# A graph network of five attention passes: self loops per head, keys behind the node work, search by accumulating comparisons, joined row in a row of its own, first graph convolution begun by parts

**Profiler page.** One profiled execution on the slowest core, in us unless ns is written; L12 is line 12 of the kernel. 1 busy time (PEld: TensorE's weight loads), 2 busy tenths in 40 slices (PEclk: granted clock), 3 DMA queues, 4 the chain that ended last, 5 costly groups with the idle time before them and its releaser, 6 DMA issues. The chain is left out here.

```text
span 6295.2 us, 96272 instructions
## 1 busy us (share of the span) xinstructions
PE 4495.7 (71%) x20660; PEld 2925.5 (46%) x20660; DVE 4915.9 (78%) x8350; ACT 2747.7 (44%) x4598; POOL 4175.7 (66%) x4380
## 2 busy tenths in 40 slices
PE   2677777647777763688888758888884777777497
PEld 1455555325555542345455434544543455555265
DVE  5788888658888885699999859999993999999601
ACT  1577777637777773233333323333331333333200
POOL 3777777557777773677777577777774777777400
PEclk9778888768888895798998869899995888888699
DMA  6666666446666661577777557777772777777576
GB/s 227 147 170 167 172 173 168 125 91 167 168 173 167 171 171 55 134 188 180 186 185 179 154 119 182 182 186 184 185 177 48 198 196 200 196 198 197 139 260 214
DMA packets 1543470, 1066.91 MB, mean 169 GB/s; under 512 B 746802, under 2 KB 1360184, under 8 KB 1543344
## 3 DMA queue, kind: packets, MB, share of 16 engines
q1 hardware_dynamic: 1061660, 592.99, 34.5%
q0 software_dynamic: 140192, 282.81, 20.0%
q10 hardware_dynamic: 341492, 189.66, 10.2%
HBM read 686.65 MB, written 463.12 MB: 183 GB/s over the span
## 5 line engine op out<-in xcount | busy, mean ns | idle before, releaser
L572 POOL DMA_INDIRECT rows<-table,ix x4080 | 3885.7, 952 | 1250.1 <-issue 1216.4
L598 PEld LDWEIGHTS ps<-cst,rows 128*128 128x128 f32 x4896 | 755.4, 227 | 495.2 <-issue 495.2
L833 ACT ACTIVATE rows<-ps 128x512 f32<-128x512 f32 x1020 | 607.2, 595 | 851.3 <-PE ps L650 820.0
L816 ACT ACTIVATE arg<-dl 128x512 f32<-128x512 f32 x510 | 319.4, 626 | 1472.6 <-DVE dl L764 1423.7
L722 DVE TENSOR_TENSOR_SCAN ex<-fl,ex,ps 128x512 f32<-128x512 bf16 x510 | 647.7, 1270 | 387.4 <-PE ps L607 386.7
L598 PE MATMUL ps<-cst,rows 128*128 128x128 f32 x4896 | 834.1, 322 | 0.0
L757 DVE TENSOR_TENSOR_SCAN Nx<-ps,Nx,fl 128x512 f32<-128x512 f32 x510 | 648.4, 1271 | 0.0
L797 DVE TENSOR_TENSOR_SCAN num<-ps,num,pv 128x512 f32<-128x512 f32 x510 | 647.7, 1270 | 0.0
L791 DVE TENSOR_TENSOR_SCAN den<-ps,den,wt 128x512 f32<-128x512 f32 x510 | 639.4, 1254 | 0.0
L596 PE MATMUL ps<-cst,rows 128*128 128x128 f32 x1632 | 317.5, 354 | 428.7 <-DMA rows<-table,ix 427.0
L650 PE MATMUL ps<-cst,num 128*128 128x128 f32 x2040 | 558.6, 289 | 0.0
(11 more groups left out here) (266 smaller groups left out, 7758.4 us busy)
## 6 DMA issues: line engine op xcount, KB each, us to landing
ends<-rows ACTq DMA_DIRECT2D x612, 256.0 KB
fl<-flags SPq DMA_DIRECT2D x1020, 128.0 KB
xd<-spread SPq DMA_DIRECT2D x1020, 128.0 KB
counts<-M SPq DMA_DIRECT2D x610, 200.0 KB
ends<-rows SPq DMA_DIRECT2D x408, 256.0 KB
rows<-table,ix POOLq DMA_INDIRECT x4080
TT<-counts SPq DMA_DIRECT2D x12, 3200.0 KB, 11.0
rows<-counts SPq DMA_DIRECT2D x12, 3200.0 KB, 11.2
```

Source lines behind the costliest of these rows:

```text
L572: pool.indirect_dma_start(out=Gt[s][:, j, h, :], out_offset=None, in_=table[:, :], in_offset=on_axis0(ix[s][:, k:k + 1])) \
L598: last = pe.matmul(cols, rows, ident, start=False, stop=(j == J - 1))
L833: act.activation(O[s][:, :, 2 * k:2 * k + 2, :], pN[:, :].rearrange("p (j c f) -> p c j f", j=2, c=2), ACT.Copy) \
```

**Timings so far.**

- median of 3 runs: 6283.54 us (6283.33 to 6292.15)
- the profiled execution: its own time, its span: 6297.02 us, 6295.2 us
- VectorE busy: 4915.9 us (78%)
- TensorE busy: 4495.7 us (71%)
- GpSimd busy: 4175.7 us (66%)
- ScalarE busy: 2747.7 us (44%)
- mean granted TensorE clock: 0.837

**Computes.**

```python
def _gat_conv(x, src, dst, num_nodes, W, a_s, a_d, heads, out_ch):   # gat1: 4 heads of 16, gat2: 1 head of 64
    h = (x @ W).reshape(-1, heads, out_ch)
    e = alpha_s[src] + alpha_d[dst]          # one logit per edge and head; self loops were appended to the edges
    e = jnp.where(e > 0, e, NEG_SLOPE * e)
    m = jax.ops.segment_max(e, dst, num_segments=num_nodes)
    w = jnp.exp(e - m[dst])
    denom = jax.ops.segment_sum(w, dst, num_segments=num_nodes)
    alpha = w / (denom[dst] + 1e-16)
    return jax.ops.segment_sum(alpha[:, :, None] * h[src], dst, num_segments=num_nodes)
...
    score = jnp.sum(q[dst] * ke, axis=-1) / jnp.sqrt(...)    # tc1, tc2: one score per edge
    a = jnp.exp(score - smax[dst])
    alpha = a / denom[dst]
    out = jax.ops.segment_sum(alpha[:, None] * (v[src] + e), dst, num_segments=n_nodes) + x @ ws + bs
...
    e = jnp.exp(logits - seg_max[target])                    # pt: a logit for each of 64 features, with an edge MLP d
...
    def lgconv(h):                                           # gc1, gc2
        return jax.ops.segment_sum(h[row] * norm, col, num_segments=N)
    return (emb_0 + lgconv(emb_0) + lgconv(lgconv(emb_0))) / 3.0
```

**Change tried.**

- Self loops (gat1, gat2): maximum, exponent, sum and reciprocal are computed on one column per head (4 or 1) instead of on 64 features; the two weights then multiply the 64 features.
- tc1, tc2: the reciprocal is taken of one column of the 64 equal denominators. pt stays as it was.
- The keys for the counts are made behind the node work of gat2 instead of ahead of it; the pass of tc1 begins to gather when they are made.
- VectorE waits at the end of the gat passes for the last gelu and no longer for the stores of the edge MLP; SyncE waits for these stores ahead of tc1 instead of pt.
- The merged row is written to a row of its own behind `ends`, without waiting for the stores of the pass; GpSimd waits for the stores instead. Indices of that row are mapped in the setup by two more operations and an addition.
- The search in the setup compares and sums in one instruction per tile instead of two.
- In gc1 and gc2 the products of the first two chunks begin with each part of the features, alternating between the chunks; before, they began when all three parts were there.

```diff
@@ -114,7 +114,7 @@
         flags = dram("flags", [G, 2, 2 * W], bf16)
-        ends = dram("ends", [EP, 128])
+        ends = dram("ends", [EP + 1, 128])
         counts = dram("counts", [WINDOWS, 128, COLS])
@@ -389,8 +389,7 @@
                 mlp_scale(dve, kind, 0, m)
-            for q in range(U):
-                dve.wait_ge(sem(f"mlp_stored{q}"), 16 * (MG // U) * (order(kind) + 1))
+            dve.wait_ge(sem("mlp_gelus"), G * (order(kind) + 1))
@@ -559,6 +558,8 @@
             pool.wait_ge(sem("tables_written"), 16 * P * (order(kind) + 1))
+            if kind == "tc1":
+                pool.wait_ge(sem("keys_made"), KTILES)
@@ -863,11 +864,11 @@
             sp.wait_ge(sem("merged"), order(kind) + 1)
+            for h in range(2):
+                sp.dma_start(ends[EP, 64 * h:64 * h + 64].rearrange("(f a) -> f a", a=1),
+                             mw[:, 4 + h:5 + h]).then_inc(sem("row_merged"), 16)
             for s in range(U):
                 sp.wait_ge(sem(f"stored{s}"), 32 * (G // U) * (order(kind) + 1))
-            for h in range(2):
-                sp.dma_start(ends[S - 1, 64 * h:64 * h + 64].rearrange("(f a) -> f a", a=1),
-                             mw[:, 4 + h:5 + h]).then_inc(sem("row_merged"), 16)
@@ -890,6 +891,8 @@
+            for s in range(U):
+                pool.wait_ge(sem(f"stored{s}"), 32 * (G // U) * (order(kind) + 1))
             pool.wait_ge(sem("row_merged"), 16 * rows_merged(kind))
@@ -948,16 +951,29 @@
-            pe.wait_ge(sem(f"{kind}_features"), P)
-            for k, (w, n) in enumerate(chunks):
+            def products(k, r):
+                w, n = chunks[k]
+                m = chunk_count(kind, k)
+                rhs = blocks[(m - 1) % 2][0:NP, 0:COLS * n].rearrange("p (w t d) -> p w t d", w=n, t=NT)
+                for t in range(NT)[r]:
+                    last = pe.matmul(ps[(m - 1) % 2][0:64, 0:WN * n], SK[:, t, :], rhs[:, :, t, :],
+                                     start=t == 0, stop=t == NT - 1)
+                if t == NT - 1:
+                    last.then_inc(sem("counts_used"), 1)
+
+            for q in range(P):
+                pe.wait_ge(sem(f"{kind}_features"), q + 1)
+                for k in range(2):
+                    m = chunk_count(kind, k)
+                    if q == 0:
+                        pe.wait_ge(sem(f"counts_in{(m - 1) % 2}"), 16 * ((m + 1) // 2))
+                        need(pe, "sums_kept", m - 2)
+                    products(k, tiles(q))
+            for k in range(2, CHUNKS):
                 m = chunk_count(kind, k)
...
                 need(pe, "sums_kept", m - 2)
-                rhs = blocks[(m - 1) % 2][0:NP, 0:COLS * n].rearrange("p (w t d) -> p w t d", w=n, t=NT)
-                for t in range(NT):
-                    last = pe.matmul(ps[(m - 1) % 2][0:64, 0:WN * n], SK[:, t, :], rhs[:, :, t, :],
-                                     start=t == 0, stop=t == NT - 1)
-                last.then_inc(sem("counts_used"), 1)
+                products(k, slice(0, NT))
             pe.wait_ge(sem("sums_kept"), chunk_count(kind, CHUNKS - 1))
@@ -1066,44 +1082,55 @@
-        def divide(c, dve, q, out):
+        def divide(c, dve, kind, q, out):
             r = tiles(q)
+            if kind in ("tc1", "tc2"):
+                share = st1[0][:, r]
+                c(dve.reciprocal(share, R[:, r, 64]))
+                c(dve.tensor_tensor(share, share, has[:, r], ALU.mult))
+                c(dve.tensor_tensor(out, R[:, r, 0:64], bc(share), ALU.mult))
+                return
             c(dve.reciprocal(out, R[:, r, 64:128]))
...
+        def head_count(kind):
+            return 4 if kind == "gat1" else 1
+
         def add_self_loops(c, dve, kind, q):
-            r = tiles(q)
-            pairs = lambda t: t.rearrange("p t (i k) -> p t i k", k=2)
-            packed = pairs(R[:, r, 64:128])
-            own = pairs(TT[0:NP, r, 0:128])
-            logit, value = own[:, :, :, 0], own[:, :, :, 1]
-            s0, top, sk, h = tmp[0][:, r, :], tmp[1][:, r, :], SK[:, r, :], H[:, r, :]
-            c(dve.tensor_tensor(s0, logit, TT[0:NP, r, 128:192], ALU.add))
-            c(dve.scalar_tensor_tensor(flat(s0), flat(s0), 0.2, flat(s0), ALU.mult, ALU.max))
-
-            for k in range(2):
-                c(dve.tensor_tensor(pairs(sk)[:, :, :, k], packed[:, :, :, 1],
-                                    has[:, r].unsqueeze(2).to_broadcast([NP, PARTS[q][1], 32]), ALU.mult))
+            r, nt, nh = tiles(q), PARTS[q][1], head_count(kind)
+            part = tmp[1][:, r, :]
+            own_arg, run_arg, top, total = (part[:, :, nh * i:nh * i + nh] for i in range(4))
+            packed = R[:, r, 64:128].rearrange("p t (h f) -> p t h f", h=nh)
+            own = TT[0:NP, r, 0:128].rearrange("p t (h f k) -> p t h f k", h=nh, k=2)
+            target = TT[0:NP, r, 128:192].rearrange("p t (h f) -> p t h f", h=nh)
+            per_head = lambda t: t.unsqueeze(2).to_broadcast([NP, nt, nh])
+            per_row = lambda t: t.unsqueeze(3).to_broadcast([NP, nt, nh, 64 // nh])
+            by_head = lambda t: t.rearrange("p t (h f) -> p t h f", h=nh)
+            h, s0 = H[:, r, :], tmp[0][:, r, :]
+            c(dve.tensor_tensor(own_arg, own[:, :, :, 0, 0], target[:, :, :, 0], ALU.add))
+            c(dve.scalar_tensor_tensor(own_arg, own_arg, 0.2, own_arg, ALU.mult, ALU.max))
+
+            c(dve.tensor_tensor(run_arg, packed[:, :, :, 1], per_head(has[:, r]), ALU.mult))
             c(dve.tensor_scalar(st1[0][:, r], has[:, r], -1.0, BIG, ALU.add, ALU.mult))
-            c(dve.tensor_tensor(sk, sk, bc(st1[0][:, r]), ALU.add))
-            c(dve.tensor_tensor(top, sk, s0, ALU.max))
-            c(dve.tensor_tensor(s0, s0, top, ALU.subtract))
-            c(dve.tensor_tensor(sk, sk, top, ALU.subtract))
+            c(dve.tensor_tensor(run_arg, run_arg, per_head(st1[0][:, r]), ALU.add))
+            c(dve.tensor_tensor(top, run_arg, own_arg, ALU.max))
+            c(dve.tensor_tensor(own_arg, own_arg, top, ALU.subtract))
+            c(dve.tensor_tensor(run_arg, run_arg, top, ALU.subtract))
             dve.sem_inc(sem("loop_args"), 1)
-            dve.wait_ge(sem("loop_exps"), 2 * part_count(kind, q))
-
-            for k in range(2):
-                c(dve.tensor_tensor(pairs(h)[:, :, :, k], packed[:, :, :, 0], pairs(sk)[:, :, :, k], ALU.mult))
-            c(dve.scalar_tensor_tensor(flat(h), flat(h), 1e-16, flat(s0), ALU.add, ALU.add))
-            c(dve.reciprocal(h, h))
-
-            c(dve.tensor_tensor(sk, sk, R[:, r, 0:64], ALU.mult))
-            c(dve.tensor_tensor(s0, s0, value, ALU.mult))
-            c(dve.tensor_tensor(sk, sk, s0, ALU.add))
-            c(dve.tensor_tensor(h, h, sk, ALU.mult))
+            dve.wait_ge(sem("loop_exps"), part_count(kind, q))
+
+            c(dve.tensor_tensor(total, packed[:, :, :, 0], run_arg, ALU.mult))
+            c(dve.scalar_tensor_tensor(total, total, 1e-16, own_arg, ALU.add, ALU.add))
+            c(dve.reciprocal(total, total))
+            c(dve.tensor_tensor(run_arg, run_arg, total, ALU.mult))
+            c(dve.tensor_tensor(own_arg, own_arg, total, ALU.mult))
+
+            c(dve.tensor_tensor(by_head(h), by_head(R[:, r, 0:64]), per_row(run_arg), ALU.mult))
+            c(dve.tensor_tensor(by_head(s0), own[:, :, :, :, 1], per_row(own_arg), ALU.mult))
+            c(dve.tensor_tensor(h, h, s0, ALU.add))
@@ -1135,7 +1162,7 @@
             elif kind in ("tc1", "tc2"):
-                divide(c, dve, q, h)
+                divide(c, dve, kind, q, h)
                 c(dve.tensor_tensor(h, h, TT[0:NP, r, 192:256], ALU.add))
@@ -1167,8 +1194,8 @@
                 act.wait_ge(sem("loop_args"), part_count(kind, q))
-                for t in (tmp[0], SK):
-                    act.activation(t[:, r, :], t[:, r, :], ACT.Exp).then_inc(sem("loop_exps"), 1)
+                args = tmp[1][:, r, 0:2 * head_count(kind)]
+                act.activation(args, args, ACT.Exp).then_inc(sem("loop_exps"), 1)
             if kind == "gat1":
@@ -1324,8 +1351,8 @@
             for t in range(NT):
-                c(dve.tensor_scalar(less[:, 0:TILES], heads, nid[:, t:t + 1], None, ALU.is_lt))
-                c(dve.tensor_reduce(st1[0][:, t:t + 1], less[:, 0:TILES], AX, ALU.add))
+                c(dve.tensor_scalar(less[:, 0:TILES], heads, nid[:, t:t + 1], 0.0, ALU.is_lt, ALU.add,
+                                    accum_out=st1[0][:, t:t + 1]))
             c(dve.tensor_scalar(st1[0][:, :], st1[0][:, :], -1.0, 0.0, ALU.add, ALU.max))
@@ -1390,6 +1417,8 @@
             c(dve.tensor_tensor(t2[:, :], t2[:, :], in_b[:, :], ALU.mult))
+            c(dve.tensor_tensor(t1[:, :], t1[:, :], t2[:, :], ALU.add))
+            c(dve.tensor_scalar(t2[:, :], t1[:, :], float(S - 1), float(EP - S + 1), ALU.is_equal, ALU.mult))
             c(dve.tensor_tensor(t1[:, :], t1[:, :], t2[:, :], ALU.add))
@@ -1556,7 +1585,7 @@
                     continue
-                if kind == "pt":
+                if kind == "tc1":
```

(16 more changed lines are left out.)

**After the run.** Run time went down by 1.0%.

The changed kernel takes 6222.73 us (median of 4 runs, 6219.43 to 6226.86), the kernel before 6287.84 us beside it: a ratio of 0.9895, 95% interval 0.9881 to 0.9909. That is 65 us less, and an interval of about 57 to 75 us.

The account below looks back on a forecast made before the run. VectorE's node work in three parts was taken to set the time between passes, later Exps waiting for ScalarE's tables. 66 + 7.5 + 7 + 1 = 81 us, shaded to 78: 6283.5 - 78 = 6205 us, between 6188 and 6226.

Parts of the forecast that it names:

- The self loops per head: At each GAT boundary: about 10 us less in part 0, about 5.2 us less in each later part, 20.5 us.
- The keys behind the node work, and the end of the wait for stores: At gat2 VectorE starts about 22.5 us earlier, gat1 gains about 3.5 us; keys behind node work cost 0 to 2 us.
- The division of tc1 and tc2: In the transformer convolutions one part's reciprocal counts in each, the rest hides; about 7.5 us saved together.
- The joined row: The merged row, written without waiting for the stores of the pass, saves about 1 us.
- The search: In the setup: gives nothing, since VectorE waits 32.6 us for input loads behind it.
- A lower clock: Strongest way to a slower end: shorter rests at boundaries lower TensorE's clock, five passes 1.6% longer, about 6297 us; chance 0.03.
- the graph convolutions: Products begun by parts: about 9.5 us earlier in the first, less 2.5 us in the second, 7 us in the sum.
- GAT: Both GAT boundaries together, with self loops, keys and store waits: 22.5 + 3.5 + 2 x 20.5 - 1 = 66 us saved.

**Why the time fell by 65 us and not by 78.**

**The main cause of the gain is the node work at the two GAT boundaries** (from the first gather of node rows behind the pass of gat1 or gat2 to the first table gather of the next pass). In the two profiled executions these boundaries are 24.9 and 44.8 us shorter, 69.7 of 72.5 us. With the full-width self loops alone put back the kernel took 6263.4 us instead of 6222.73, and the boundaries grew by 21.3 and 22.8 us. With the keys alone put ahead of the node work it took 6246.44 us, and the second boundary grew by 20.1 us.

**The self loops per head** were forecast at 20.5 us for each boundary: about 10 us in the first of the three parts of the node work, and of the two later parts only what stands behind Exp, 5.2 us each. The trace gave 20.9 us (gat1) and 21.8 us (gat2). The forecast let VectorE's waits for ScalarE's Exp in the later parts stay at 23.3 us; they grew to 34.3 us. Most of what was saved ahead of Exp turned into waiting and so counted for nothing, as the price had it, and what was saved behind it counted in full. In a later part of gat2 the stretch from the first operation behind Exp to the bias went from 7.94 to 3.26 us. The shorter Exp itself gave about 0.9 us more, which the forecast had not counted: two of 0.63 us, partly overlapped, became one of 0.22. The 3.35 us reciprocal became one of 0.21 us with one head (gat2) and 0.35 us with four (gat1).

**The keys behind the node work, and the end of the wait for stores**, were forecast to let VectorE start the node work 22.5 us earlier in gat2 (no keys and no stores of the edge MLP to wait for ahead of it) and 3.5 us in gat1 (no stores). It started 23.4 and 4.0 us earlier, counted from the first gather of node rows. The keys, counted at 18.8 us, were forecast to cost 0 to 2 us between the end of node work and the first table gather. That gap went from 22.4 to 22.8 us. But they only just fit: they took 21.9 us there, with a wait of 3.54 us for TensorE, and ended 0.85 us ahead of that gather.

**The division of tc1 and tc2** was forecast at 7.5 us. The boundaries behind these passes (to tc2 and to pt) are 2.8 and 3.6 us shorter, 6.4 together. Most of the three reciprocals was indeed hidden: a part of 9 tiles lost (3753 - 216) + (771 - 170) = 4138 ns of reciprocal and mask, one of 8 tiles (3353 - 204) + (691 - 169) = 3671 ns, and all three together would have been 11.5 us at each boundary.

**The joined row** was forecast at 1 us. From the last scan to the first gather of node rows, tc1, tc2 and pt gained 0.3, 0.4 and 0.3 us. At the two GAT passes this stretch took 18.6 and 19.6 us before and 21.4 and 20.4 us in the trace of the changed kernel; with the new row and the full-width self loops it took 18.6 and 19.4 us. So the new row is not what lengthened it. In gat1 VectorE's wait for the streams' states, which are moved ahead of the row's writing, grew from 7.09 to 9.35 us. In the four runs that take back something else, tc1, tc2 and pt took 13.8 to 14.4 us, against 15.1 to 15.7 before: about 1 us less at each.

**The search** was forecast at nothing, and the trace agrees: its 25 tiles went from 41.2 to 28.7 us, and the wait for input loads behind it from 32.6 to 48.3 us. The first table gather did not move forward (158.8 us before, 161.2 after).

**A lower clock** was the forecast's way to a slower end: TensorE's granted clock falls and the five passes run 1.6% longer. It did not come: the mean clock was 0.843 where it had been 0.837, and the passes took 5237.9 us where they had taken 5242.4. The price given for it does not add up either: 1.6% of 5242 us is 84 us, which makes 6205 us 6289 and not 6297.

**The step that failed is the graph convolutions.** The products of the first two chunks now begin with each of the three parts of the features, in turn between the two chunks. This was forecast to make the convolutions 7 us shorter (9.5 us won in the first, 2.5 lost in the second); in the trace they are 2.9 us longer.

- The first won 6.6 us (140.1 to 133.5 us from its features to the turn of its sums). After the last part 5.06 us of the first chunk remained, where 4 were forecast and 13.49 had stood before. Then TensorE waited 7.4 us for the load of the third chunk, and that chunk took 12.96 us instead of 11.01. The forecast had not counted the slower products behind the pauses. The 5.06 us are of this kind too: behind a wait of 3.86 us, at a granted clock of 0.72, 16 instructions took what takes 3.62 us in the steady stretch. The four other runs all begin the first convolution by parts, and it took 133.7 to 136.0 us in them.
- The second lost 9.4 us (152.1 to 161.5 us), where 2.5 were forecast. The forecast saw that alternating holds the first buffer longer, but not by how much. The load of the second chunk is issued only at the end of the first convolution and takes 18.0 us, so TensorE, bound to take the second chunk's first part in turn, stood 2.65 us with work for the first chunk left. It finished the first chunk 32.3 us behind the start of the turn instead of 23.4. The next load could only then begin, and TensorE stood 7.70 us more, with 12.67 us for the chunk behind the pause. Without alternating in the second convolution it took 150.7 us begun whole and 150.6 us with its first chunk by parts: alternating cost 10.9 us, and beginning by parts neither cost nor won. In the latter run the load of the first chunk took 12.6 us and landed only when the last part of the features was about ready, so there was nothing to win.

So of the 81 us in the forecast's sum, which was then shaded to 78, 72.5 came in the profiled pair. The graph convolutions fell short by 9.9 us, GAT gave 3.7 us more than its 66, and the other 2.3 us are the balance of smaller differences. No run takes back the division, the joined row, the search or the first convolution alone, so their shares rest on traces. The median of the runs fell by 65 us (57 to 75 by the interval): the profiled execution of the kernel before was 9.2 us longer than its median, that of the changed kernel 1.8 us. Where in the kernel these 7 us lie is not shown; with the second convolution begun whole the median was 6214.49 us.

The slower products show in the granted clock. These are busy times of the changed kernel in the third chunk of the first convolution, in a steady stretch behind it and in the third chunk of the second convolution (stretch, its us; busy us of TensorE, its weight loads, VectorE, ScalarE and GpSimd with instructions; granted TensorE clock, share of the DMA engines, GB/s):

```profile
5911.30:5924.10 12.80, 12.78 (x50) 7.81 (x51) 0.00 (x0) 0.00 (x0) 0.00 (x0) 0.84 0.66 234
5935.00:6025.00 90.00, 86.83 (x399) 54.04 (x399) 0.00 (x0) 3.02 (x8) 0.00 (x0) 1.00 0.76 265
6072.35:6084.86 12.51, 12.51 (x51) 7.65 (x51) 0.00 (x0) 0.00 (x0) 0.00 (x0) 0.86 0.64 237
```

In the steady stretch the clock is 1.00, the higher of its two levels (2.4 GHz). In the chunks behind the pauses of 7.4 and 7.70 us the mean is 0.84 and 0.86, so a part of each ran at the lower level (1.2 GHz), and they took 12.96 and 12.67 us instead of 11.0. In the pauses themselves it was 0.81 and 0.78: it fell there, and rose again only within the chunk. The Trainium skill, TensorE: Matmul & The Clock Gate, Part 1, says that the array is cold at half its clock after idling and full when busy; the trace agrees.

**What to carry to other kernels.**

Read node work between passes by which engine paces each part: shortening what stands ahead of a wait that another engine ends only lengthens that wait, and what stands behind it counts in full. A side task can be moved into a gap that the timeline shows (22.4 us for 18.8 us of keys here), but leave slack: here the keys took 21.9 us in that place and came out even. With two buffers, finish one before touching the other: here working at both in turn set both free late, and the next load, not the products, then set the time.

**What the runs showed of the hardware that was not expected.**

- Compare and sum in one instruction (`accum_out`) took 1062 ns for 816 columns and a second instruction, DVE_READ_ACCUMULATOR, of 83 ns; the compare alone had taken 645 ns and the sum 1002 ns. So the two cost 1.15 us against 1.65 us, and the comparison alone became 0.42 us slower by accumulating. The Trainium skill, VectorE: DVE Perf Modes, section "Two Vector instructions with no wait between them", says that an operation which writes out its accumulator is two instructions; the trace shows both.
- A reciprocal costs 6.25 ns for each further column (3353 ns for 512, 3753 ns for 576), a tensor_tensor 1.0 ns (692 and 758 ns). The fixed part dominates for narrow ones: mostly 0.17 to 0.22 us for 8 to 36 columns of anything simpler than a reciprocal.
- Of two chunk loads of 3.2 MB in flight together the later one lands late: issued 2.9 us behind the other it took 18.0 us, the earlier 12.6 us. In the steady stretch, where they hardly overlap, such loads took 10.7 to 12.4 us.
